# One common, finer order of the pieces of two sequences on all engines, in two phases of a transformer tower

### What does this kernel compute?

```python
def reference(x, L0_tok_W, ...):
    ...
    h = _L0_tok_ref(x, L0_tok_W, L0_tok_b)          # 5-tap TDNN over time, ReLU
    h = h + _L0_attn_ref(_layernorm(h, axis=-1), L0_attn_Wq, L0_attn_Wk, L0_attn_Wv, L0_attn_Wo)   # 8 heads of 64, full softmax, + its input
    h = h + _L0_ffn_ref(_layernorm(h, axis=-1), ...)                 # 8 experts, each row to its best one
    h = h + _L1_attn_ref(_layernorm(h, axis=-1), L1_attn_W_qkv, ...) # 8 heads of 16, 32 rows to each side
    h = h + _L1_ffn_ref(_layernorm(h, axis=-1), ...)                 # causal attention of 2 heads of 64, then 8 experts, all of them, weighted
    return h

def _L0_attn_ref(x, Wq, Wk, Wv, Wo):
    ...
    dots = jnp.einsum('bhqd,bhkd->bhqk', q, k) * scale
    attn = jax.nn.softmax(dots, axis=-1)
    out = jnp.einsum('bhqk,bhkd->bhqd', attn, v)
    out = out.transpose(0, 2, 1, 3).reshape(b, n, INNER)
    out = jnp.einsum('bne,ce->bnc', out, Wo)
    return out + x
```

### What does the change do?

`PIECES`, `SHARE_A`, `SHARE_C` and the empty stages are gone. `WORK` lists the pieces of each stage once for all engines: for each piece, how many pieces back the pieces lie that must have ended first, and the chain of engines that it goes through with an estimated time on each (`X` stands for a DMA's way). `plan` runs through one sequence alone, gives each piece its earliest start, scales the starts to a whole of 1, moves each sequence by 1/2 and sorts; each engine gets the turns of the pieces that it takes part in. The stages get more `yield`s: the first attention's heads are cut per key tile instead of per head, the banded attention's maxima and scores per PSUM bank instead of per row tile, and the causal attention's projection, maxima and heads in the same way. In the first norm of phase A, VectorE's subtraction for hT_lo stands ahead of the addition to h. Nothing else of the computation differs.

```diff
@@ -97,35 +97,108 @@
                gateT_ready=1, gateT_stored=16)
 
 
-PIECES = {"tdnn": 2, "norm0": 2, "qkv": 11, "maxima": 13, "heads": 9, "out0": 6, "norm1": 2, "route": 3,
-          "combine": 2, "norm2": 2, "bproj": 6, "bmax": 4, "bheads": 4, "bout": 2, "norm3": 2, "cproj": 3, "cmax": 2,
-          "cheads": 4, "cout": 2, "cgate": 3}
-SHARE_A = {"tdnn": 6, "norm0": 6, "qkv": 11, "maxima": 13, "heads": 26, "out0": 14, "norm1": 6, "route": 4}
-SHARE_C = {"combine": 3, "norm2": 6, "bproj": 9, "bmax": 10, "bheads": 14, "bout": 4, "norm3": 6, "cproj": 10, "cmax": 5,
-           "cheads": 10, "cout": 4, "cgate": 5}
-
-
-def in_order(stages, runs, share):
+
+def ring(n, depth, chain, first=1, start=0):
+    return [((u + first if u < depth else depth,), chain) for u in range(start, n)]
+
+
+def attention0():
+    where, pieces = {}, []
+    for i in range(H0 + 1):
+        if i < H0:
+            for t in range(NT):
+                where["s", i, t] = len(pieces)
+                before = (len(pieces) - where["s", i - 1, t],) if i else (len(pieces) + 1,)
+                pieces.append((before, (("PE", .33), ("ACT", .49))))
+        if i:
+            where["p", i - 1] = len(pieces)
+            before = (len(pieces) - where["s", i - 1, NT - 1],) + ((len(pieces) - where["p", i - 2],) if i > 1 else ())
+            pieces.append((before, (("PE", 1.86), ("ACT", .49))))
+    return pieces
+
+
+def attention1():
+    where, pieces = {}, []
+    for t in range(NT + 1):
+        if t < NT:
+            for u in range(4 * t, 4 * t + 4):
+                where["s", u] = len(pieces)
+                before = (len(pieces) - where["s", u - 2],) if u >= 2 else (len(pieces) + 1,)
+                on = (("POOL", 1.15),) if u % 4 == 3 else ()
+                pieces.append((before, (("PE", .68), ("ACT", .6), ("DVE", .45 if on else 1.15)) + on))
+        if t:
+            where["p", t - 1] = len(pieces)
+            before = tuple(len(pieces) - where["s", u] for u in range(4 * t - 4, 4 * t))
+            pieces.append((before + ((len(pieces) - where["p", t - 2],) if t > 1 else ()), (("PE", 3.0), ("DVE", .5))))
+    return pieces
+
+
+TURN = ((1,), (("PE", .9), ("ACT", .5)))
+WORK = {
+    "tdnn": [((1,), (("PE", 3.1), ("ACT", .5))), ((1,), (("SP", .05), ("PE", .9), ("ACT", .5)))],
+    "norm0": [((1,), (("DVE", 4.6),)), TURN, ((1,), (("DVE", 1.1),))],
+    "qkv": ring(H0, 4, (("PE", .48), ("ACT", .97), ("SP", .05), ("DVE", 1.1))) + [((4,), (("PE", .65), ("ACT", .6)))] * NT,
+    "maxima": [((1, 4), (("PE", .33), ("DVE", .92)))] + ring(H0 * NT // 2, 2, (("PE", .33), ("DVE", .92)), start=1)
+    + [((1, 2), (("PE", .5), ("ACT", 2.7)))],
+    "heads": attention0(),
+    "out0": [((1,), (("SP", .05), ("X", 2.2), ("DVE", .5))), ((1,), (("SP", .05), ("X", 2.2))), ((1,), (("SP", .05), ("X", 5.0))),
+             ((1,), (("DVE", 3.2),)), ((1,), (("PE", 4.2),)), ((1,), (("DVE", .75),))],
+    "norm1": [((1,), (("DVE", 4.1),)), TURN, ((1,), (("DVE", .55),))],
+    "route": [((1,), (("PE", 1.0), ("DVE", 1.7))), ((1,), (("ACT", .25),)), ((2,), (("PE", .5),)), ((1, 2), (("DVE", 1.6),)),
+              ((1,), (("POOL", 3.0),))],
+    "combine": [((1,), (("POOL", 3.0), ("X", 2.0))), ((1,), (("DVE", 1.1),))],
+    "norm2": [((1,), (("DVE", 4.1),)), TURN, ((1,), (("DVE", .55),))],
+    "bproj": [((2,), (("POOL", 5.0),))] + ring(4, 4, (("PE", .63), ("ACT", .49), ("DVE", .6)), 2) + [((1, 2, 3, 4), (("DVE", 5.6),))]
+    + [((5,), (("PE", 1.2), ("ACT", .85), ("DVE", .85)))] * 2,
+    "bmax": [((1, 2, 3, 8), (("PE", .45), ("DVE", .56)))] + ring(4 * NT, 4, (("PE", .45), ("DVE", .56)), start=1)
+    + [((1, 2, 3, 4), (("PE", 1.7), ("DVE", 2.8)))],
+    "bheads": attention1(),
+    "bout": [((1,), (("PE", .9), ("ACT", .49), ("DVE", .55))), ((1,), (("PE", 1.4), ("DVE", .6)))],
+    "norm3": [((1,), (("DVE", 6.0),)), TURN, ((1,), (("DVE", .55),))],
+    "cproj": ring(NT, 3, (("PE", .48), ("ACT", .66))) + [((1, 2, 3), (("DVE", 7.0),))]
+    + ring(2, 2, (("PE", .9), ("ACT", .97), ("SP", .05), ("DVE", 1.1))),
+    "cmax": [((1, 2), (("PE", .33), ("DVE", .43)))] + ring(H2 * NT, 4, (("PE", .33), ("DVE", .43)), start=1)
+    + [((1, 2, 3), (("PE", .4), ("ACT", .8)))],
+    "cheads": ring(H2 * NT, 3, (("PE", .42), ("ACT", .38), ("DVE", .65))) + [((1, 2, 3, 4), (("PE", 1.8), ("DVE", .53))),
+                                                                            ((1,), (("PE", 1.8), ("DVE", .53)))],
+    "cout": [((1,), (("PE", .9), ("ACT", .49), ("DVE", .55))), ((1,), (("PE", .48), ("ACT", .49), ("SP", .1), ("DVE", .55)))],
+    "cgate": [((1,), (("PE", 1.0), ("DVE", .4))), ((1,), (("ACT", .25),)), ((1,), (("DVE", .6),)), ((1,), (("PE", .9), ("ACT", .5))),
+              ((1,), (("SP", .05),))]}
+ATTENTION0 = ["tdnn", "norm0", "qkv", "maxima", "heads", "out0", "norm1", "route"]
+LAYER1 = ["combine", "norm2", "bproj", "bmax", "bheads", "bout", "norm3", "cproj", "cmax", "cheads", "cout", "cgate"]
+
+
+def plan(names, count, slots):
+
+
+    pieces = [p for name in names for p in WORK[name]]
+    ended, began, last = {}, {}, 0.0
+    for k, (lags, chain) in enumerate(pieces):
+        began[k] = last = max([last] + [ended[k - lag] for lag in lags if k >= lag])
+        ended[k] = last + sum(us for _, us in chain)
+    whole = max(ended.values())
+    order = {e: [] for _, chain in pieces for e, _ in chain}
+    for _, k, r in sorted((r / slots + began[k] / whole, k, r) for r in range(count) for k in began):
+        for e, _ in pieces[k][1]:
+            order[e].append(r)
+    return order
+
+
+def in_order(engine, stages, runs, names, order):
 
 
     def through(run):
-        for name in share:
-            going = stages[name](run)
-            for k in range(PIECES[name]):
-                next(going)
-                yield
-            assert next(going, "done") == "done", name
-
-    whole = sum(share.values())
-    turns = []
-    for r, run in enumerate(runs):
-        at = r * whole / 2
-        for name in share:
-            for k in range(PIECES[name]):
-                turns.append((at, r))
-                at += share[name] / PIECES[name]
+        for name in names:
+            n = sum(e == engine for _, chain in WORK[name] for e, _ in chain)
+            if n:
+                going = stages[name](run)
+                for _ in range(n):
+                    next(going)
+                    yield
+                assert next(going, "done") == "done", name
+
     going = [through(run) for run in runs]
-    for _, r in sorted(turns):
+    for r in order[engine]:
         next(going[r])
     for g in going:
         assert next(g, "done") == "done"
...
@@ -706,20 +760,19 @@
                                 if i >= 2 and t == 0:
                                     act.wait_ge(s["pv_psum"], z.at("pv_psum", i - 1))
                                 fn(z.P[:, i % 2, t, :], bank[:, z.b + t, 0:T], ACT.Exp, scale=ROOT).then_inc(s["exp_done"], 1)
+                                yield
                         if i:
                             act.wait_ge(s["pv_psum"], z.at("pv_psum", i))
                             fn(z.U[0:D0 + 1, i - 1, :], bank[0:D0 + 1, z.b + 3, 0:T], ACT.Copy).then_inc(s["u_ready"], 1)
-                        yield
+                            yield
 
                 def route(z):
                     act.wait_ge(z.s["logits_shift"], z.at("logits_shift", 1))
                     fn(z.ge[:], z.lm[:], ACT.Exp).then_inc(z.s["gate_exp"], 1)
                     yield
-                    yield
-                    yield
-
-                in_order({"tdnn": tdnn, "norm0": norm(0), "qkv": qkv, "maxima": maxima, "heads": heads, "out0": nothing(PIECES["out0"]),
-                          "norm1": norm(1), "route": route}, runs, SHARE_A)
+
...
@@ -765,13 +818,13 @@
                             i = v.tensor_scalar(z.hn[:, t, :], z.h[:, t, :], z.mv[:, t, 0:1], z.rstd[:, t:t + 1],
                                                 ALU.subtract, ALU.mult)
                         i.then_inc(z.s["hn_ready"], 1)
+                        yield
+                        dve.wait_ge(z.s["hnT_psum"], z.at("hnT_psum", k + 1))
+                        dve.wait_ge(z.s["hnT_hi"], z.at("hnT_hi", k + 1))
+                        lower(z.hT_lo[:, INNER], bank[:, z.b + 1, 0:TP], z.hT_hi[:, INNER]).then_inc(z.s["hnT_lo"], 1)
                         if k == 0:
                             dve.wait_ge(z.s["hn_ready"], z.at("hn_ready", 1))
                             link(z, v.tensor_tensor(z.h[:], z.h[:], z.hn[:], ALU.add))
-                        yield
-                        dve.wait_ge(z.s["hnT_psum"], z.at("hnT_psum", k + 1))
-                        dve.wait_ge(z.s["hnT_hi"], z.at("hnT_hi", k + 1))
-                        lower(z.hT_lo[:, INNER], bank[:, z.b + 1, 0:TP], z.hT_hi[:, INNER]).then_inc(z.s["hnT_lo"], 1)
                         yield
                     return stage
...
```

(30 more changed lines are left out.)

99 lines of the change are left out of this document (28 added, 71 removed).

### What does the profiler show before the change?

The page is one execution under the profiler, slowest core; times in us unless marked ns, Lnnn a source line. Parts: engine busy times, 40 slices in busy tenths (PEclk is TensorE's granted clock), DMA queues, the critical chain, the costliest instruction groups (busy, mean ns, idle before and its releaser), DMA issues. The chain is left out here.

```text
span 3266.7 us, 37605 instructions
## 1 busy us (share of the span) xinstructions
PE 2362.6 (72%) x13420; PEld 1355.3 (41%) x13420; DVE 1634.4 (50%) x4593; ACT 1074.6 (33%) x2295; POOL 307.2 (9%) x396
## 2 busy tenths in 40 slices
PE   3777776767777656966666666666666579999999
PEld 1333333333333333643333333443433346666665
DVE  5444445454455433457777777777777721111111
ACT  2333443333344321312222222222222234444443
POOL 1000000000000000021100100001111001111111
PEclk7787777777788777976666676676666679999999
DMA  3011111111111101120000000000000011112110
GB/s 109 23 28 24 28 31 34 24 25 24 29 25 30 33 12 42 46 70 6 13 8 8 8 8 11 8 8 8 8 10 11 6 48 48 48 48 70 48 48 29
DMA packets 65317, 93.48 MB, mean 29 GB/s; under 512 B 15056, under 2 KB 59148, under 8 KB 61550
## 3 DMA queue, kind: packets, MB, share of 16 engines
q1 hardware_dynamic: 60462, 76.58, 8.5%
q0 software_dynamic: 4672, 14.51, 1.4%
HBM read 61.07 MB, written 14.02 MB: 23 GB/s over the span
## 5 line engine op out<-in xcount | busy, mean ns | idle before, releaser
L1755 ACT ACTIVATE s_arena<-bank,s_m_b 128x371 f32<-128x371 f32 x512 | 254.9, 571 | 343.7 <-PE bank L1711 343.7
L1720 PE MATMUL bank<-s_arena,s_down 128*128 128x371 f32 x1024 | 340.7, 474 | 0.0
L1779 DVE TENSOR_TENSOR s_arena<-bank,s_arena 128x371 f32<-128x371 f32 x128 | 69.7, 545 | 530.8 <-PE bank L1720 530.8
L613 PE MATMUL bank<-s_arena,s_V 128*65 128x371 f32 (+1 forms) x768 | 275.7, 496 | 0.7 <-ACT s_arena L711 0.7
L1720 PEld LDWEIGHTS bank<-s_arena,s_down 128*128 128x128 f32 x1024 | 190.1, 190 | 102.4
L795 DVE TENSOR_REDUCE s_Mx<-bank 128x2 f32<-128x742 f32 x192 | 170.1, 925 | 65.0 <-PE bank L583 62.1
L583 PE MATMUL bank<-s_arena 64*128 64x371 f16 x384 | 112.9, 396 | 120.0 <-DVE s_Mx L795 104.3
L695 ACT ACTIVATE s_arena<-bank 9x3072 f16<-9x3072 f32 x16 | 43.5, 2718 | 453.6 <-PE bank L589 453.6
L708 ACT ACTIVATE s_arena<-bank 128x371 f32<-128x371 f32 x384 | 163.4, 480 | 47.7 <-PE bank L605 35.5
L604 PE MATMUL bank<-s_arena 128*128 128x371 f16 x384 | 143.8, 375 | 43.7 <-ACT s_arena L695 43.7
L1322 ACT ACTIVATE s_arena<-bank 96x512 f32<-96x512 f32 x192 | 113.9, 593 | 175.2 <-PE bank L1146 133.5
(11 more groups left out here) (334 smaller groups left out, 5142.7 us busy)
## 6 DMA issues: line engine op xcount, KB each, us to landing
s_arena<-gateT_all SPq DMA_DIRECT2D x16, 1484.0 KB, 6.6
s_arena<-s_arena SPq DMA_DIRECT2D x160, 96.0 KB, 2.0
s_arena<-parts_all SPq DMA_DIRECT2D x16, 742.0 KB, 5.8
s_down<-in_m_W POOLq DMA_DIRECT2D x4, 2048.0 KB, 8.4
s_arena<-sorted_x SPq DMA_DIRECT2D x54, 64.0 KB, 1.8
sorted_y<-s_arena SPq DMA_DIRECT2D x54, 64.0 KB, 1.5
s_rows_in<-in_x SPq DMA_DIRECT2D x16, 187.5 KB, 2.3
out<-s_h_all SPq DMA_DIRECT2D x32, 64.0 KB
```

The lines of the kernel that those rows point to most:

```text
L613: n = mm(bank[0:D0 + 1, z.b + 3, 0:T], z.V[0:ROWS[k], k, hd, :], z.P[0:ROWS[k], hd % 2, k, :], start=k == 0, stop=k == NT - 1)
L1720: i = mm(bank[:, 4 + n % 2, 0:T], down[:, e, c, :], d.hid[:, c, :], start=c == 0, stop=c == FC - 1)
L1755: nc.scalar.activation(d.hid[:, c, :], hid_bank(n, c), ACT.Gelu_apprx_tanh, bias=res["m1_b1"][:, e, c:c + 1]).then_inc(s["gelu_done"], 1)
```

### How long did it take before?

| | before |
|---|---|
| median of 3 runs | 3269.9 us (3267.17 to 3270.99) |
| profiled execution, its own time | 3268.77 us |
| its span | 3266.7 us |
| TensorE (PE) busy | 2362.6 us, 72% |
| VectorE (DVE) busy | 1634.4 us, 50% |
| ScalarE (ACT) busy | 1074.6 us, 33% |
| GpSimd (POOL) busy | 307.2 us, 9% |
| mean granted TensorE clock | 0.784 of full |

### Faster or slower?

Slower: a run takes 2.7% more time than it did.

The changed kernel takes 3360.2 us (median of 4 runs, 3356.75 to 3361.26) against 3270.4 us before: a ratio of 1.0272, 95% interval 1.0254 to 1.029. It is slower by 2.7%, where 3115 us was forecast.

The account below looks back on a forecast made before the run. The prediction took TensorE's gaps to set phase A's pace and VectorE, busy 599.64 of 800 us, as phase C's target: 3270 - 88 - 72 = 3110 us, stated as 3115, range 2995 to 3280.

Parts of the forecast that it names:

- The first step: Phase A: a third of TensorE's 16.4 us a sequence of waits for VectorE is won, 5.5 x 16 = 88 us.
- VectorE's wait for the spread reciprocals: Phase A: VectorE stands 67.7 us there; the plan puts 5.0 us of the other sequence's pieces into that transfer.
- The second step: Phase C: finer pieces let VectorE switch sequence in short waits, winning a quarter of 18.2 idle us, 4.5 x 16 = 72 us.
- The clock: Granted clock, 0.78 and 0.68 in the two stretches, may rise with a denser TensorE; nothing counted for it.
- The other side: A one-sequence plan misfits two; finer switches cost 2 us in each of 32 passes, 3334 us; slower at 0.16.

### Why was the prediction wrong?

**The outcome and its cause.** The change made the kernel 2.7% slower, 3360.2 against 3270.4 us. Phase A became 65 us shorter. Phase C lost about 157 us: 145 between its first and last banded maximum, as its period a sequence rose from 74.9 to 85.3 us, and 13 from there to phase D's first matmul. The cause is the places that the new plan gives the pieces of phase C. With phase A as changed, coarse pieces at the old places take 3183.4 us and at the plan's places 3310.1; fine pieces take 3209.4 and 3360.2. So the places cost 127 us with coarse and 151 us with fine pieces; the finer grain costs 26 and 50. None of the loss is in phase B or D: from phase A's last scatter to phase C's first banded maximum it is 224.7 us before and 224.0 after, and phase D's up matmuls span 595.9 and 595.0.

**How the places cost time.** VectorE is the busiest engine of phase C, 599.64 of 800 us before. Over nine orders of the same work its own work and issue stayed at 58.4 to 60.3 us a sequence, and the rest of the period, its waits, went from 14.0 to 25.0 us. At the plan's places they grow in two parts of a sequence, and putting either part back alone won its share of the 130 us between 3310.1 us and the 3180.6 us with only the second half at the plan's places. First, the start (combine, norm, banded projection), 48 us: the banded projection runs with nothing of the other sequence beside it, so VectorE waits 2.3 and then 0.9 us for its tiles, and the causal projection's values follow with 0.7 us each; these waits were 60.9 us in 9.8 sequences, and 8.7 in 10.2 with the start back. Second, the banded maxima and heads, 80 us: all twelve banded maxima stand in one run ahead of the causal projection's last pieces, and VectorE then waits for the normalising's matmuls, the causal maxima and the causal exponents, 32.5, 15.7 and 11.5 us in 9.8 sequences; with these stages back, 2.1 us of the first is left and the others are gone. Other waits of VectorE grew meanwhile, so these rows tell where the time went and the times of the two kernels tell how much. That both norms stand back to back, with TensorE idle behind them for some 10 us a sequence, isn't a loss against the kernel before, which had that too (72.8 + 34.1 us in 11 sequences). Inside the second part it was not tried which of maxima and heads weighs more.

**Why the plan picks such places.** This part is argued from the change's own numbers and not shown. It places a piece by the time at which one sequence alone would reach it. By the change's list of durations that run takes 87.6 us in phase C, with 64.7 us of it on VectorE, and the next sequence is set half of it, 43.8 us, later: less than VectorE's 64.7 us alone. The real period is 73 us or more. Places taken where every engine is free need not be those at which the busiest engine has its work spread. But phase A warns against a plain rule. There the same list gives a lone run of 81.0 us, an offset of 40.5 and 44.5 us of TensorE's work, so the work exceeds the offset too, and the plan's places won time. The excess is larger in phase C, 64.7 over 43.8; whether that makes the difference stays open.

**The first step, phase A: right in direction, its size met partly by luck.** The prediction took a third of three of TensorE's waits in phase A as won, 5.5 us a sequence or 88 us in all; 65 us were. The three waits (for the maxima, their transpose and the output projection) fell in the same 1000 us from 98.0, 71.0 and 61.1 us to 85.9, 15.7 and none. With 13.8 sequences there before and 14.6 after, that is 9.7 us a sequence less, nearly twice the 5.5. VectorE's wait for the spread reciprocals went from 63.5 to 14.5 us, as the prediction had it. But the prediction had no term for what the new order would add: TensorE now waits 42.7 us for VectorE's subtraction that makes the low part of a norm's output and 17.2 us for other such subtractions, 4.1 us a sequence together, where no wait of this kind was over 5.1 us. The time from one sequence's first scatter to the next fell by 4.1 us, from 72.5 to 68.4, and the last sequence, which runs alone at its end, gave some 8 us more. That the places made the gain is shown in part: with phase A's fine pieces at the old places its last scatter is back at 1232.8 us. Coarse pieces at the new places were not tried there.

**The second step, phase C: this one failed.** It took a quarter of VectorE's 18.2 idle us a sequence, 72 us in all, as won, since finer pieces would let it switch sequence within short waits. (The 18.2 also holds the short gaps between its own instructions; its waits alone were 15.5.) The reverse came: the waits rose from 15.5 to 25.0 us a sequence, and it was busy 536.54 of 800 us instead of 599.64. Two things were wrong in it. The finer grain doesn't help at either set of places; it costs 26 us at the old and 50 at the plan's. And the step counted idle time as if any new order took some away, without reading, piece by piece, what the new list sets between a producer and its consumer on VectorE. The list can be written out before anything runs: it has hT_lo directly ahead of the values' low parts made from it, and the last causal maximum directly ahead of the first causal exponents. In the trace those two are waits of 3.2 us a sequence each (32.2 and 32.4 us, met in 10 sequences), which the kernel before had not or hardly (0.8 us in all).

**The clock.** The prediction counted nothing for it. The mean granted clock went from 0.78 to 0.83 in 100 to 1100 us, where TensorE's busy time rose from 690.07 to 754.48 us. In 1700 to 2500 us it went from 0.68 to 0.64, while TensorE's matmuls there fell from 4141 to 3579. It isn't the cause of the main loss: coarse pieces at the plan's places had 0.68, as before, and lost 127 us all the same. It isn't cleared for the 50 us that fine pieces add to those, since only there it fell to 0.64. At the old places it is: fine pieces had 0.70 against 0.68 and cost 26 us.

**The other side.** The rival named was that a plan made from one undisturbed sequence is wrong when two share the engines, so that each finer switch costs a wait: 2 us more in each of 32 passes, 3334 us. Its first half is the outcome for phase C; the finer switches were the smaller part, 26 or 50 us against 127 or 151 for the places. And its 2 us a pass are a mean of two that differ: phase A's 16 passes won 4 us each, and phase C's lost about 10 each. It deserved more than the 0.16 given to it.

The Trainium skill's Perfetto Trace Analysis, in Optimization Strategy, has the reader find the gaps of the engine in question within one regime and what blocks each. The traces agree in that the rows of VectorE's gaps within phase C led to the two groups of stages whose return won 48 and 80 us.

### What carries over to other kernels?

When one fixed order serves two interleaved chains, write the new list out for the busiest engine and ask of each consumer what stands between it and its producer; a wait with no other work beside it is paid in every pass (here VectorE's waits were 25.0 us a sequence in the worst order and 14.0 in the best). Don't trust places taken from a lone run's latencies before both chains have run with them: the same recipe won 65 us in one phase and lost 157 in another. And don't judge places and piece size together: here the places moved phase C by 127 us, the grain by 26. Break equal places on purpose: with phase C's order the same but for seven adjacent pairs that float rounding had swapped, its banded maxima span 1102.0 instead of 1121.6 us.

### What did the runs show that was not expected?

One adjacent swap in the order (a banded-heads piece ahead of the other sequence's last causal-heads piece) is worth 2 to 4 us of a period of 73.4 us. And an order can leave TensorE long single waits and still be as fast as the best: with only the second half of phase C at the plan's places, TensorE's two largest waits for VectorE reached 6.9 and 6.4 us at a time, yet the kernel took 3180.6 us. With all coarse pieces at the old places they reached 6.6 and 5.0 us, and the kernel took 3183.4. VectorE's own waits were 14.0 and 14.3 us a sequence.
